# A graph kernel's merged stage in another order: edge ends two steps ahead of the nodes, sums joined early

**Profiler page.** One profiled execution on the slowest core, in us unless ns is written; L12 is line 12 of the kernel. 1 busy time (PEld: TensorE's weight loads), 2 busy tenths in 40 slices (PEclk: granted clock), 3 DMA queues, 4 the chain that ended last, 5 costly groups with the idle time before them and its releaser, 6 DMA issues.

```text
span 1914.6 us, 26721 instructions
## 1 busy us (share of the span) xinstructions
PE 1308.9 (68%) x7942; PEld 1001.5 (52%) x7942; DVE 1266.2 (66%) x4635; ACT 863.4 (45%) x1849; POOL 1346.4 (70%) x1215
## 2 busy tenths in 40 slices
PE   5777775665555545589899998989898899960000
PEld 3454443443334434477777777777777777750000
DVE  6888773434434434577786777687777867746997
ACT  1222121222111212266565666566565656645998
POOL 7777757777777777677787777777777777834442
PEclk9878787778777777799999999999999999965555
DMA  8999968987777876565666666565666656525775
GB/s 247 301 292 286 294 167 214 214 189 178 189 185 169 191 183 155 152 161 134 151 142 144 141 144 154 130 161 128 161 138 146 152 133 144 141 34 177 238 238 172
DMA packets 323252, 338.49 MB, mean 177 GB/s; under 512 B 159819, under 2 KB 279205, under 8 KB 323109
## 3 DMA queue, kind: packets, MB, share of 16 engines
q1 hardware_dynamic: 257253, 249.61, 43.6%
q0 software_dynamic: 65856, 87.18, 25.9%
HBM read 209.30 MB, written 146.56 MB: 186 GB/s over the span
## 4 chain that ended last, share of the span: by engine, by line
DVE 34%; PE 17%; issue 4%; ACT 2%; POOL 1%; DMA 1%; DVEq 0%; SPq 0%; ACTq 0%; POOLq 0%
DVE arena L822 8%; PE bank L1121 8%; DVE arena L936 4%; PE bank L1067 3%; DVE arena L850 3%; PE bank L1070 2%; PE bank L1081 2%; PE bank L1077 2%; DVE arena L896 2%; DVE arena L920 2%; DVE arena L923 1%; DVE arena L845 1%; DVE kept_x L853 1%; DVE arena L853 1%; DVE kept_c L865 1%
## 5 line engine op out<-in xcount | busy, mean ns | idle before, releaser
L487 POOL DMA_INDIRECT arena<-m_table,ptr x392 | 396.3, 1011 | 133.0 <-issue 120.2
L560 POOL DMA_INDIRECT sum_table<-arena,put_sum x196 | 310.2, 1583 | 102.9 <-issue 56.3
L487 POOL DMA_INDIRECT arena<-node_table,dst_t x196 | 188.6, 962 | 84.0 <-issue 48.8
L532 POOL DMA_INDIRECT node_table<-arena x196 | 192.5, 982 | 69.7 <-issue 55.2
L487 POOL DMA_INDIRECT kept_x<-x,arena x196 | 186.3, 951 | 59.6 <-issue 59.6
L789 DVE TENSOR_TENSOR arena<-bank,arena 96x512 f32<-96x512 f32 x49 | 33.6, 686 | 292.3 <-ACT arena L597 288.0
L616 ACT ACTIVATE arena<-bank 96x512 f32<-96x512 f32 (+1 forms) x294 | 153.3, 538 | 145.2 <-PE bank L1070 79.3
L1030 PE MATMUL bank<-ident,arena 128*96 128x128 f32 x392 | 77.9, 363 | 198.7 <-DMA arena<-m_table,ptr 198.7
L845 DVE TENSOR_TENSOR arena<-bank,arena 96x512 f32<-96x512 f32 x147 | 99.5, 677 | 166.4 <-ACT arena L616 166.4
L597 ACT ACTIVATE arena<-bank 96x512 f32<-96x512 f32 x49 | 29.1, 594 | 392.7 <-PE bank L1030 392.7
L1081 PEld LDWEIGHTS bank<-w2r,arena 97*128 97x128 f32 x1176 | 150.7, 191 | 94.1 <-DVE arena L845 67.6
(11 more groups left out here) (140 smaller groups left out, 3123.4 us busy)
## 6 DMA issues: line engine op xcount, KB each, us to landing
arena<-node_table SPq DMA_DIRECT2D x98, 576.0 KB, 4.6
node_table<-arena SPq DMA_DIRECT2D x49, 768.0 KB
sum_table<-arena SPq DMA_DIRECT2D x51, 400.0 KB, 6.8
arena<-sum_table SPq DMA_DIRECT2D x48, 400.0 KB, 3.8
arena<-x_columns SPq DMA_DIRECT2D x98, 192.0 KB, 3.6
node_table<-x SPq DMA_DIRECT2D x48, 384.0 KB, 5.9
out<-arena SPq DMA_DIRECT2D x48, 384.0 KB, 2.9
arena<-src_line SPq DMA_DIRECT2D x98, 128.0 KB, 3.8
```

The source lines that it names most:

```text
L487: return pool.indirect_dma_start(out=into, out_offset=None, in_=table, in_offset=bass.IndirectOffsetOnAxis(ap=idx, axis=0)).then_inc(done, 16)
L532: pool.indirect_dma_start(out=node_table, in_=m12[:, b % 3, j, :], in_offset=None, out_offset=bass.IndirectOffsetOnAxis(ap=put_agg[:, t:t ...
L560: pool.indirect_dma_start(out=sum_table, in_=sums[:, b % 2, j, :], in_offset=None, out_offset=bass.IndirectOffsetOnAxis(ap=put_sum[:, t:t ...
```

**Timings so far.**

- median of 3 runs: 1918.6 us (1916.02 to 1919.34)
- the profiled execution: 1916.37 us, its span 1914.6 us
- TensorE matmul busy: 1308.9 us (68%)
- VectorE busy: 1266.2 us (66%)
- ScalarE busy: 863.4 us (45%)
- GpSimd busy: 1346.4 us (70%)
- granted TensorE clock, mean: 0.835

**Reference program.**

```python
# N = 50000 nodes, E = 25000 edges (dst sorted), D = 96, 4 heads, float32
def _egnn_conv(x, src, dst, edge_attr, W_msg, W_edge, W_root, b):
    msg = x[src] @ W_msg + edge_attr @ W_edge
    agg = jax.ops.segment_max(msg, dst, num_segments=x.shape[0])
    agg = jnp.where(jnp.isneginf(agg), 0.0, agg)
    return agg + x @ W_root + b
c1 = leaky_relu(_egnn_conv(X, src, dst, edge_attr, W1_msg, W1_edge, W1_root, b1))
c2 = leaky_relu(_egnn_conv(c1, src, dst, edge_attr, W2_msg, W2_edge, W2_root, b2))
x = _layernorm(x + c2)
# attention over the edges, at the rows of src and dst
q = (x[src] @ qW).reshape(e, HEADS, dh); k, v = x[dst] @ kW, x[dst] @ vW   # by heads
exp_s = jnp.exp(jnp.clip(jnp.einsum('ehd,ehd->eh', q, k), -10.0, 10.0))
norms = segment_sum(exp_s, src)[src]
res = segment_sum((exp_s / (norms + 1e-08))[:, :, None] * v, src)
out = _layernorm(x + (x + res))
```

**Patch.** The merged stage keeps its operations, their sizes and their number, and puts them in another order.

- The units of nodes come two steps (`LAG`) behind the edge groups: step s works on the destinations of group s and on nodes 2(s-2) and 2(s-2)+1. The stage thus has two steps with no nodes at its start and two with little but nodes at its end.
- The raw rows have rings of their own: three buffers for nodes, two for destinations. The sums have three buffers where they had two.
- The matmuls that join the sums of group s-2 stand near the start of step s, behind the values made in step s-1. Before, the values were made and joined within one step.
- GpSimd fetches the destination rows before the rows of `m2_table`; the adds into `sum_table` stay three groups behind.
- Within a step TensorE, ScalarE and VectorE have new program orders, and some waits move with them.

```diff
@@ -45,7 +45,8 @@
...
-    RAW = 5
+    RAW_NODES = 3
+    LAG = 2
...
         carve = carver(arena, ARENA)
-        raw = [carve(TG, NODE) for _ in range(RAW)]
+        raw_nodes = [carve(TG, NODE) for _ in range(RAW_NODES)]
+        raw_ends = [carve(TG, NODE) for _ in range(2)]
...
-        sums = carve(2, TG, DV)
+        sums = carve(3, TG, DV)
...
         def x1_of(n):
 
-            return group_c(n // 2) if n % 2 == 0 else group_x(n // 2 - 1)
+            return group_c(n // 2) if n % 2 == 0 else group_x(n // 2)
+
+
+
+        units, k_node, k_ends = [], {}, {}
+        for s in range(G + LAG):
+            if s >= LAG:
+                k_node[2 * (s - LAG)] = len(units)
+                units.append(("nodes", 2 * (s - LAG)))
+            if s < G:
+                k_ends[s] = len(units)
+                units.append(("ends", s))
+            if s >= LAG:
+                k_node[2 * (s - LAG) + 1] = len(units)
+                units.append(("nodes", 2 * (s - LAG) + 1))
+
+        def nodes_of(s):
+
+            return 2 * (s - LAG) if LAG <= s < G + LAG else None
+
+        def raw_of(k):
+            kind, i = units[k]
+            return raw_nodes[i % RAW_NODES] if kind == "nodes" else raw_ends[i % 2]
 
...
 
 
...
@@ -540,27 +567,27 @@
...
-            for g in range(G + 3):
-                if g < G:
-                    wait(pool, e_src_added, g - 1)
-                    for j in range(TG):
-                        t = g * TG + j
-                        fetch(m2_got[:, g % 2, j, :], m2_table, ptr[:, t:t + 1], e_m2_got[g % 2])
-                    k = 3 * g + 1
-                    wait(pool, u_pre_made, k - RAW + 1)
-                    for j in range(TG):
-                        t = g * TG + j
-                        fetch(raw[k % RAW][:, j, :], node_table[0:N, :], dst_t[:, t:t + 1], e_dst_got[g % 2])
-                b = g - 3
+            for s in range(G + 3):
+                if s < G:
+                    if s >= 2:
+                        wait(pool, u_pre_made, k_ends[s - 2] + 1)
+                    for j in range(TG):
+                        t = s * TG + j
+                        fetch(raw_ends[s % 2][:, j, :], node_table[0:N, :], dst_t[:, t:t + 1], e_dst_got[s % 2])
+                    wait(pool, e_src_added, s - 1)
+                    for j in range(TG):
+                        t = s * TG + j
+                        fetch(m2_got[:, s % 2, j, :], m2_table, ptr[:, t:t + 1], e_m2_got[s % 2])
+                b = s - 3
                 if b >= 0:
                     wait(pool, *turn(e_put, b - 1, PUT))
                     wait(pool, e_sums_made, b + 1)
                     for j in range(TG):
                         t = b * TG + j
                         pool.indirect_dma_start(
-                            out=sum_table, in_=sums[:, b % 2, j, :], in_offset=None,
+                            out=sum_table, in_=sums[:, b % 3, j, :], in_offset=None,
                             out_offset=bass.IndirectOffsetOnAxis(ap=put_sum[:, t:t + 1], axis=0),
-                            compute_op=ALU.add).then_inc(e_put[b % 2], 16)
+                            compute_op=ALU.add).then_inc(e_put[b % 3], 16)
 
             for g in range(LAST + 1):
...
@@ -622,64 +649,69 @@
...
+                                                bias=shift[:, t % 2, at + r:at + r + 1])
                 return made
 
-            for g in range(G + 3):
-                s, b1_, b2_ = g - 1, g - 1, g - 2
-                if 0 <= s <= G:
-                    wait(act, l_var_made, s + 1)
-                    nc.scalar.activation(var[:, s % 2, :], var[:, s % 2, :], ACT.Sqrt,
+            for s in range(G + LAG + 2):
+                t, b, joined, n1, n2_before = s - 1, s - 1, s - 2, nodes_of(s), nodes_of(s - 1)
+                if s < G:
+                    k = k_ends[s]
+                    wait(act, e_dxT_done, s + 1)
+                    wait(act, u_root_done, k - 1)
+                    nc.scalar.copy(unit_xT[0:D, k % 2, :], bank[4][0:D, :]).then_inc(e_dxT_made, 1)
+                if n1 is not None:
+                    slope_c1(k_node[n1])
+                if 0 <= joined < G:
+                    wait(act, e_joined, joined + 1)
+                    wait(act, *turn(e_put, joined - 3, PUT))
+                    nc.scalar.copy(rows_of(sums[:, joined % 3]), bank[7][:, 0:TG * DV]).then_inc(e_sums_made, 1)
+                if 0 <= b < G:
+                    wait(act, e_dstT_done, b + 1)
+                    wait(act, e_kv_done, b)
+                    nc.scalar.copy(endsT[0:D, 1, :], bank[4][0:D, :]).then_inc(e_dstT_made, 1)
+                if 0 <= t <= G + LAG:
+                    wait(act, l_var_made, t + 1)
+                    nc.scalar.activation(var[:, t % 2, :], var[:, t % 2, :], ACT.Sqrt,
                                          bias=eps[:, 0:1]).then_inc(l_std_made, 1)
-                if 0 <= b2_ < G:
-                    wait(act, e_clip_made, b2_ + 1)
-                    wait(act, e_joined, b2_)
+                if n2_before is not None:
+                    slope_c2(k_node[n2_before + 1])
+                if s < G:
+                    slope_c1(k_ends[s])
+                if 0 <= b < G:
+                    wait(act, e_q_done, b + 1)
+                    wait(act, e_score_made, b)
+                    nc.scalar.copy(rows_of(q_sb), bank[4][:, 0:TG * D]).then_inc(e_q_copied, 1)
+
+                measured_n1, measured_n2 = nodes_of(t), nodes_of(t - 1)
+                if measured_n1 is not None or measured_n2 is not None:
+                    wait(act, l_shift_made, t + 1)
+                if measured_n2 is not None:
+                    made = normalize(t, measured_n2 + 1, 0)
+                    if measured_n1 is None:
+                        made.then_inc(l_x1_made, 1)
+                if 0 <= b < G:
+                    wait(act, e_clip_made, b + 1)
+                    wait(act, e_joined, b)
                     nc.scalar.activation(vals[:, :, D:DV], clipped[:], ACT.Exp).then_inc(e_exp_made, 1)
-                if g < G:
-                    wait(act, e_dxT_done, g + 1)
-                    wait(act, u_root_done, 3 * g)
-                    nc.scalar.copy(unit_xT[0:D, (3 * g + 1) % 2, :], bank[4][0:D, :]).then_inc(e_dxT_made, 1)
-                    slope_c1(3 * g)
-                if 0 < g <= G:
-                    slope_c2(3 * g - 1)
-                if 0 <= b1_ < G:
-                    wait(act, e_srcT_done, b1_ + 1)
-                    wait(act, e_q_done, b1_)
+                if n1 is not None:
+                    slope_c2(k_node[n1])
+                if s < G:
+                    wait(act, e_srcT_done, s + 1)
+                    wait(act, e_q_done, s)
                     nc.scalar.copy(endsT[0:D, 0, :], bank[4][0:D, :]).then_inc(e_srcT_made, 1)
-                if 0 <= s <= G:
-                    wait(act, l_shift_made, s + 1)
-                    if s > 0:
-                        made = normalize(s, 2 * s - 1, 0)
-                    if s == G:
-                        made.then_inc(l_x1_made, 1)
-                if g < G:
-                    slope_c1(3 * g + 1)
-                    slope_c2(3 * g)
-                if 0 <= b1_ < G:
-                    wait(act, e_dstT_done, b1_ + 1)
-                    wait(act, e_kv_done, b1_)
-                    nc.scalar.copy(endsT[0:D, 1, :], bank[4][0:D, :]).then_inc(e_dstT_made, 1)
-                if 0 <= s < G:
-                    normalize(s, 2 * s, TG).then_inc(l_x1_made, 1)
-                if 0 <= b2_ < G:
-                    wait(act, e_joined, b2_ + 1)
-                    wait(act, *turn(e_put, b2_ - 2, PUT))
-                    nc.scalar.copy(rows_of(sums[:, b2_ % 2]), bank[7][:, 0:TG * DV]).then_inc(e_sums_made, 1)
-                if g < G:
-                    slope_c1(3 * g + 2)
-                    slope_c2(3 * g + 1)
-                if 0 <= b1_ < G:
-                    wait(act, e_q_done, b1_ + 1)
-                    wait(act, e_prod_made, b1_)
-                    wait(act, e_score_made, b1_)
-                    nc.scalar.copy(rows_of(q_sb), bank[4][:, 0:TG * D]).then_inc(e_q_copied, 1)
+                if measured_n1 is not None:
+                    normalize(t, measured_n1, TG).then_inc(l_x1_made, 1)
+                if n1 is not None:
+                    slope_c1(k_node[n1 + 1])
+                if s < G:
+                    slope_c2(k_ends[s])
 
             for g in range(LAST + 1):
...
@@ -845,97 +877,102 @@
...
-            for g in range(G + 2):
-                w, s, b1_, b2_ = g % 2, g - 1, g - 1, g - 2
-                if g < G:
-                    rows, c2 = group_x(g), group_c(g)
...
+            for s in range(G + LAG + 2):
+                w, t, b, n1, n2_before = s % 2, s - 1, s - 1, nodes_of(s), nodes_of(s - 1)
+                if n1 is not None:
+                    leaky_c1(k_node[n1])
+                if s < G:
+                    rows, c2 = group_x(s), group_c(s)
```

(197 more changed lines are left out.)

68 lines of the change are left out of this document (21 added, 47 removed).

**Estimate beforehand.** In the merged stage GpSimd's floor of 18.07 us a step, with TensorE close, was to set the pace; 28 us from steady steps and 8 us at the start made 36 us, 1918.6 to 1883 us, range 1868 to 1908.

**Outcome.** Change in run time: -1.8%.

The changed kernel takes 1883.9 us (median of 4 runs, 1882.3 to 1884.7) beside 1919.0 us for the kernel before on the same chip: a ratio of 0.982, 95% interval 0.980 to 0.984. The profiled execution has a span of 1881.4 us where it was 1914.6.

What follows compares the result with a forecast made beforehand.

Steps and rivals of the forecast that it cites:

- the undisturbed step of 18.07 us: Merged stage, kernel before: GpSimd's twelve indirect DMAs from one group's first add (899.75) to the next (917.82), taken as its floor.
- TensorE's work as 90.7% of 18.07 us: Merged stage: TensorE taken as busy 16.4 us of a step, at a granted clock of 0.97.
- GpSimd's floor sets the pace after the change: Merged stage: with TensorE's wait of about 1 us gone and the copy earlier, GpSimd's 18.07 us sets each step.
- TensorE can make up after a slow step: Merged stage: with 16.4 us of work, TensorE can recover after a step at a lower clock.
- the 17.3 us that was guessed for TensorE with its waits: Merged stage after the change: TensorE's step, 16.4 us of work plus the waits that stay, perhaps 17.3 us.
- The term of the steady steps: Merged stage, 45 steps between first and 46th adds: 0.69 us each above the floor, 31 us, of which 28 counted.
- The term of the end: End of merged stage: two steps of nodes with no fetch to cover them, but sums ready sooner; nothing counted.
- The start: Start of merged stage, no nodes in two steps: most of a 6.86 us wait and a like one go, 8 us.
- The strongest way to the other side: Merged stage: longer VectorE-ScalarE loop, every step 19.4 us, 29 us more, 8 us back, 1939 us; slower given 0.09.

**Why the prediction was right.**

The prediction was 1883 us and the kernel took 1883.9 us. Its account of the changed kernel held. That the sum came within 1 us of the time is luck: its terms were off by 2 to 8 us each, some up and some down.

**Main cause.** In the old order TensorE joined a group's sums in the same step in which VectorE made their values, and waited 0.99 us for them in each step. That closed a loop through TensorE, ScalarE and VectorE, with no instruction of GpSimd in it, that took 17.77 us at best and 18.07 us where VectorE's comparison of the sources lay beside an add of GpSimd (1.55 us for 1.27). The loop had nothing to spare: in one step of four, in which TensorE's clock fell to 1.2 GHz, it took 21.19 us, and nearly all of that was lost. So the mean step was 18.76 us, though GpSimd, whose twelve indirect DMAs take 18.07 us, could have gone faster. With the join moved to the head of the next step in the otherwise old kernel (and GpSimd adding one group later, to fit), TensorE's shortest step is 15.49 us, GpSimd's 18.07 us become the step, and the kernel takes 1871.2 us (ratio 0.974, 0.970 to 0.978); the whole change gives a ratio of 0.982 (0.980 to 0.984).

**What it had wrong of the kernel before.** It took the undisturbed step of 18.07 us for GpSimd's floor and the rest for waits on top of it. The floor is right, but the step of that length in the old order was the loop's as well: it stood at 18.07 us only by VectorE's 0.28 us. It also took TensorE's work as 90.7% of 18.07 us, 16.4 us; over that stretch the mean step is 18.76 us, so it is 17.0 us at a clock of 0.97. At a clock of 1.00, in the changed kernel with one add left out, TensorE was busy for 659 of 700 us, 16.0 us a step, so the claim that it can catch up still held.

**"GpSimd's floor sets the pace after the change": right.** In the changed kernel no row of GpSimd in the steady stretch has more than 0.3 us of idle time ahead of it. With one of its four adds left out the changed kernel took 1831.1 us, a step of 17.02 us instead of 18.32. That is 1.30 of the 1.9 us that an add costs; then a loop through the loads of node rows sets the step. The same edit in the kernel before brought 0.8% (1901.9 us), and GpSimd then waited 2.1 us a step for VectorE: there the loop of the other engines set the pace.

**"TensorE can make up after a slow step": right.** Its steps in the changed kernel run 21.42, 16.70, 17.19 and 16.78 us behind each other, where they ran 21.19, 17.77, 18.05 and 18.08. The shortest are below the 17.3 us that was guessed for TensorE with its waits.

**The term of the steady steps was too large: 28 us counted, 20.1 us measured.** The sum took 18.07 us as the floor, from one step of GpSimd in the old order, and 3 us off for what might stay. The mean step after is 18.32 us, 0.25 us above that floor, 11 us in 45 steps. Mean ns in the groups of GpSimd, the kernel before (850 to 1650 us) and the kernel after (850 to 1600 us):

```profile
L560 POOL DMA_INDIRECT sum_table<-arena,put_sum x169 | 267.5, 1583 | 66.8 <-issue 48.9 <-ACT arena L674 17.9
L487 POOL DMA_INDIRECT arena<-m_table,ptr x172 | 184.6, 1073 | 52.4 <-issue 52.4
L487 POOL DMA_INDIRECT arena<-node_table,dst_t x172 | 165.7, 963 | 65.2 <-issue 42.7 <-DVE kept_x L853 16.5 <-ACT arena L674 6.1
```

```profile
L587 POOL DMA_INDIRECT sum_table<-arena,put_sum x164 | 265.0, 1616 | 50.0 <-issue 47.9 <-ACT arena L674 2.1
L514 POOL DMA_INDIRECT arena<-node_table,dst_t x165 | 171.9, 1042 | 50.3 <-issue 48.1 <-ACT arena L674 2.1
L514 POOL DMA_INDIRECT arena<-m_table,ptr x165 | 162.9, 987 | 50.3 <-issue 50.3
```

Four of each, and twelve times 0.305 us of issue, make 18.24 us a step after: 4 x (1.616 + 1.042 + 0.987) + 3.66. The same sum makes 18.14 us before. So 0.07 us of the 0.25 come from reading the floor off one short step, and 0.10 us from longer instructions in the new order (the adds and the destination fetches got longer, the fetches from `m2_table` shorter). The last 0.08 us are mostly the first of the 45 steps, which took 20.67 us because GpSimd waited 2.87 us in it for VectorE's sum of the destinations (L885); the other 44 take 18.27 us.

**The term of the end was left at nothing, and 5.8 us came.** The sums of a group are ready sooner, so the last groups of adds come sooner (from the 46th to the 49th group they begin 40.4 us apart instead of 50.5), although two steps with nodes alone stand at the end: 53.6 us from the 46th group of adds to the last stage instead of 59.4.

**The start: 8 us counted, 10.3 us measured** from the first fetch to the first add, less 2.8 us by which the stage itself began later, in parts of the program that did not change. The four terms sum to 33.4 us of the span, where 36 us were forecast; the medians differ by 35.1 us.

**The strongest way to the other side did not come.** It said that the new order would lengthen the loop between VectorE and ScalarE, so that every step takes 19.4 us. The mean step is 18.32 us, and TensorE's shortest are 16.6 us.

**What the other parts of the change do.** The two steps of lag between destinations and nodes do nothing to the total: without them the kernel took 1881.2 us (0.981), because they give 9.4 us at the start and take 10.7 us at the end. The rings of their own for raw rows bring 0.4% alone in the old order (1910.7 us), but the new order can't do without them: with one ring of five the changed kernel took 2041.4 us, steps of 21.9 us, since the fetch of the destinations then waited 4.30 us for VectorE's sum of nodes and TensorE 3.98 us for the fetch. Whether the third buffer of sums matters in the new order was not tried; the old kernel with two buffers and the join moved had steps of 18.07 us.

**What to carry to other kernels.**

When two engines have nearly the same time per step, look at which of them is in the chain that ended last, and ask how fast it could run undisturbed: here a loop of 17.77 us at best, of 18.76 us on average with its slow steps, held back an engine that needs 18.07, and taking work from that engine brought little. Once TensorE's steps could go down to 15.5 or 16.7 us, the slow ones cost nothing. Look for a value that is made and used within one step by two engines in turn, and put its use at the head of the next step; here that edit alone (1916 to 1871 us) was worth at least as much as the new order of the whole stage. A new order moves the point at which buffers come free, so a shared ring that cost 0.2 us a step in one order cost 3.6 us in another.

**What the runs showed of the hardware that was not expected.**

In the kernel before, GpSimd's instruction for a fetch of 128 rows took from 0.94 to 1.70 us, and the long ones stood beside certain instructions of VectorE. In order of time:

```profile
1207.67 0.54 DVE L863 TENSOR_TENSOR kept_c<-kept_c,arena 128x384 f32<-128x384 f32 x1
1207.75 1.37 POOL L487 DMA_INDIRECT arena<-m_table,ptr  x1 [0.30 <-issue]
...
1214.49 0.94 POOL L487 DMA_INDIRECT arena<-node_table,dst_t  x1 [0.30 <-issue]
1214.72 0.56 DVE L853 TENSOR_TENSOR kept_c<-arena 128x384 f32<-128x384 f32 x1
```

The fetch beside L863 (and L865 behind it) took 1.37 us, where the third from the same table in that step took 0.94 us. The fetch of destination rows, longer rows but 128 as well, took 0.94 us though it overlapped a sum of VectorE (L853), so not every overlap costs. Over the steady steps the first fetch from `m2_table` of a step, which meets L863 to L867, took 1.34 us on average before, and 1.03 us in the changed kernel, where it stands elsewhere, while the destination fetches went from 0.96 to 1.04 us. The Trainium skill, "SBUF — State Buffer", section "Who interferes with whom", says that an instruction of VectorE with two inputs in SBUF contends with GpSimd's reads of SBUF; the 1.37 us agree with that, but no run here moved only VectorE's instructions, so the cause is argued and not shown. The same section infers that `tensor_tensor` leaves the writing of descriptors alone. The 0.94 us beside L853 agree with that and the 1.37 us do not, and the measurement stands. The instruction of VectorE need not be a sum: with one ring of five in the changed kernel the first destination fetch of each step took 1.47 us, beside a comparison. VectorE's instructions lengthen too: its comparison took 1.55 us beside an add of GpSimd for most of its time, and 1.27 us in other steps.

The clock fell in the changed kernel as well, after TensorE had waited 4.17 us for destination rows. Busy us by engine and the granted clock (1.00 is 2.4 GHz), kernel after:

```profile
1129.00:1132.00 3.00, 0.27 (x2) 0.26 (x3) 2.48 (x11) 0.00 (x0) 2.43 (x2) 0.93 0.80 207
1132.00:1135.00 3.00, 3.00 (x10) 1.84 (x9) 0.00 (x0) 0.58 (x1) 2.39 (x3) 0.50 0.39 25
```

The mean granted clock from 900 to 1600 us is 0.96 in both kernels. The change did not spare the clock's falls; it put them where TensorE had time to lose. In the kernel before the fall at 1232 us came after two stretches of 3 us in which TensorE was busy for 2.23 and 1.81 us, with no single wait longer than about 1 us; why it fell there in one step of four was not settled.
